# Attention steps in a new order, values of both sequences as one product, gate by token, histogram tables contiguous per tile, low weights split before the ids' copy

## The diff under test

In the order of the source:

- The values of both sequences are one product with 128 columns (each sequence has its tokens, one column of their sum, and zeros up to 64), four matmuls for eight. ScalarE copies each sequence's values to both halves of the partitions: the first to SBUF, the second within PSUM. Heads of the probabilities are 64 wide, padded with ones.
- The gate's product has tokens on the partitions, so that its 16 scores are written into the token's row, and the transposition goes from the row to the table of scores. Rows have three buffers.
- The pooling's two vector operations write and read PSUM where they wrote and read `diff`.
- Each engine's list is in a new order. TensorE before: first half of the scores, transposition of hn, second half, q and k, transposition of hn2, scores' transposition, values, pooling, output, gate, transposition of the output, of the probabilities, projection. After: both halves of the scores, transposition of hn, output, q and k, transposition of the output, of hn2, values, pooling, scores' transposition, projection, gate, transposition of the probabilities. VectorE makes the second sequence's mixed values of tile i in step i, before the softmax's sum, and the keys after the probabilities.
- The one-hot tables have the tile ahead of the value and the experts innermost, so that a tile's operand for the histogram is contiguous. The tables of constants are one for three, in fewer steps.
- The low part of the first expert's weights is split at slots 0, 0, 1 and 3 of the last shared group, two of the pieces ahead of the copy of the ids, where it was at 1, 3, 5 and 7 behind it.

```diff
 REM = C - MAIN
-VR = 2 * WIN + 1
+VR = 2 * SECOND
...
 ROUTE_GROUP, HOT_GROUP, IDS_GROUP = (FIRST_GROUP + SEARCH_GROUPS + n for n in range(3))
 SPREAD = GROUPS
-TABLE_STEPS = 3 * SPREAD + 1 + 10
-
-
+TABLE_STEPS = 3 * SPREAD + 1 + 2 + GROUP
+
+
...
         up_to = sb("up_to", [128, SE, PARTS, GROUP])
-        owned = sb("owned", [128, SETS, SE, HI])
+        owned = sb("owned", [128, SETS, HI, SE])
...
-        row = [sb(f"row{p}", [TT, ROW], scope=att) for p in range(2)]
-        scoreT = [sb(f"scoreT{p}", [EXPERTS, TT], scope=att) for p in range(2)]
...
         pos_lo = sb("pos_lo", [TT, TE], U16, hot)
-        hot_hi = sb("hot_hi", [TT, EXPERTS, HI, TILES], BF16, hot)
-        hot_lo = sb("hot_lo", [TT, EXPERTS, LO, TILES], BF16, hot)
+        hot_hi = sb("hot_hi", [TT, SETS, TILES, HI, SE], BF16, hot)
+        hot_lo = sb("hot_lo", [TT, SETS, TILES, LO, SE], BF16, hot)
         hot.close()
 
         w_hi = [sb(f"w_hi{p}", [128, 2, 2, F_EXP], F32R) for p in range(2)]
...
         ps_pt = [bank[2], bank[3]]
-        ps_pt_both = pair[1][0:2 * WIN, :, 0:3 * SP_].rearrange("p b (a n) -> p b a n", a=3)
+        ps_pt_both = pair[1][0:VR, :, 0:3 * SP_].rearrange("p b (a n) -> p b a n", a=3)
         ps_qk = bank[4][0:HC, 0:4 * TT].rearrange("p (a n) -> p a n", a=4)
-        ps_v = bank[5][0:VR, 0:SEQS * C].rearrange("p (s c) -> p s c", s=SEQS)
-        ps_sct = bank[7][0:TT, 448:448 + EXPERTS]
+        ps_v, ps_v1 = (bank[5][0:VR, s * C:(s + 1) * C] for s in range(SEQS))
+        ps_sct = [bank[0][0:EXPERTS, 372:372 + TT]] * (TILES - 3) + [bank[4][0:EXPERTS, 0:TT]] * 3
         ps_hT = bank[6][0:HC, 0:KC * TT].rearrange("p (k n) -> p k n", k=KC)
         ps_pool = bank[6][0:TT, 256:256 + C]
         ps_o = bank[7][0:SP_, 0:C]
...
-            def exponentials_by_head(t, p):
+            def exponentials_by_head(t, p, heads):
 
                 act.wait_ge(max_ready, 2 * upto(t, -1) + 1)
-                for h in range(HALF):
+                for h in heads:
                     scores = ps_s[0][0:SP_, h * WIN:(h + 1) * WIN]
                     nc.scalar.activation(scores, scores, ACT.Exp, bias=minus_max[p][:, h:h + 1],
                                          accum_out=ssum[p][:, h:h + 1])
...
+                if live(i, 0):
+                    count_ge(act, prob_ready, upto(i, -1))
+                    exponentials_by_head(i, par, range(0, HALF // 2))
                 if live(i, 1):
                     t, p = i + 1, (par + 1) % 2
                     act.wait_ge(hnT_mm, upto(t, 0))
                     count_ge(act, v_mm, upto(t, -2))
-                    for k in range(KC):
-                        ins = nc.scalar.copy(
-                            hnT[p][0:HC, k, :, 0:2 * WIN].rearrange("p s (a m) -> p s a m", a=2),
-                            ps_hT[:, k, :].rearrange("p (s m) -> p s m", s=SEQS)
-                            .unsqueeze(2).to_broadcast([HC, SEQS, 2, WIN]))
-                    ins.then_inc(hnT_ready, 1)
+                    nc.scalar.copy(hnT[p][0:HC, :, :, 0:WIN], ps_hT.rearrange("p k (s m) -> p k s m", s=SEQS)
+                                   ).then_inc(hnT_ready, 1)
                 if live(i, 0):
-                    t, p = i, par
-                    count_ge(act, prob_ready, upto(t, -1))
-                    exponentials_by_head(t, p)
+                    exponentials_by_head(i, par, range(HALF // 2, HALF))
+                    exponentials_at_once(i).then_inc(exp_done, 1)
...
-                if live(i, 1):
-                    t, p = i + 1, (par + 1) % 2
-                    act.wait_ge(v_mm, upto(t, 0))
-                    count_ge(act, vs0_ready, upto(t, -2))
-                    nc.scalar.copy(v_sb[p][:], ps_v[:, 0, :]).then_inc(v_ready, 1)
...
-                if live(i, -2):
-
-                    t, p = i - 2, par
-                    act.wait_ge(gate_mm, upto(t, 0))
-                    count_ge(act, sct_mm, upto(t, -2))
-                    if not (isinstance(t, int) and t < 2):
-                        act.wait_ge(row_stored[p], stored_of(t, p, -2))
-                    nc.scalar.activation(scoreT[p][:], ps_gate[t], ACT.Tanh, scale=0.5).then_inc(gate_tanh, 1)
...
+                if live(i, 1):
+                    t, p = i + 1, (par + 1) % 2
+                    act.wait_ge(v_mm, upto(t, 0))
+                    count_ge(act, vs0_ready, upto(t, -2))
+                    for half in range(2):
+                        ins = nc.scalar.copy(v_sb[p][half * SECOND:(half + 1) * SECOND], ps_v[0:SECOND])
+                    ins.then_inc(v_ready, 1)
...
+                if live(i, 1):
+                    for half in range(2):
+                        ins = nc.scalar.copy(ps_v1[half * SECOND:(half + 1) * SECOND], ps_v[SECOND:VR])
+                    ins.then_inc(v1_ready, 1)
+                if live(i, -3):
+
+                    t, r = i - 3, (i - 3) % ROWS
+                    act.wait_ge(sct_mm, upto(t, 0))
+                    nc.scalar.copy(scoreT[r][:], ps_sct[t]).then_inc(row_ready, 1)
+                if live(i, -2):
+                    t, r = i - 2, (i - 2) % ROWS
+                    act.wait_ge(gate_mm, upto(t, 0))
+                    if t >= ROWS:
+                        act.wait_ge(row_stored[r], stored_of(t))
+                    nc.scalar.activation(row[r][:, C:ROW], ps_gate, ACT.Tanh, scale=0.5).then_inc(gate_tanh, 1)
...
+                tn = i + 1
+                h_in = h_all[:, bass.ds(tn, 1), :].rearrange("p a c -> p (a c)") if live(i, 1) else None
                 if live(i, -2):
                     dve.wait_ge(r_mm, upto(tr, 0))
+                    count_ge(dve, gate_tanh, upto(tr, -1))
                     dve.tensor_tensor(h_out, h_out, ps_r, ALU.add).then_inc(res_seq, 1)
                     dve.wait_ge(res_seq, m + 1)
                     apart(dve)
                     dve.bn_stats(stats2[:, 0:6], h_out).then_inc(res_seq, 1)
+                    variance(stats2, res_seq, m + 2, var2_ready)
+                if live(i, 1):
+                    count_ge(dve, hnT_mm, upto(tn, -2))
+                    dve.wait_ge(rstd1_ready, upto(tn, 0))
+                    normalised(hn[(par + 1) % 2][:], h_in, stats1, rstd1[(par + 1) % 2]).then_inc(hn_ready, 1)
                 if live(i, 0):
                     t, p = i, par
                     dve.wait_ge(s_mm, 2 * upto(t, -1) + 1)
                     count_ge(dve, exp_done, upto(t, -2))
                     greatest(p, 0)
                 if live(i, -2):
-                    variance(stats2, res_seq, m + 2, var2_ready)
-                if live(i, 1):
-
-                    t, p = i + 1, (par + 1) % 2
-                    dve.wait_ge(hnT_ready, upto(t, 0))
-                    dve.tensor_reduce(hnT[p][0:HC, :, :, VR - 1], hnT[p][0:HC, :, :, 0:WIN], AX.X,
-                                      ALU.add).then_inc(hsum_ready, 1)
-                if live(i, -2):
-                    count_ge(dve, hn2T_mm, upto(tr, -2))
-                    if not (isinstance(tr, int) and tr < 2):
-                        dve.wait_ge(row_stored[par], stored_of(tr, par, -2))
+                    count_ge(dve, hn2T_mm, upto(tr, -ROWS))
+                    if tr >= ROWS:
+                        dve.wait_ge(row_stored[tr % ROWS], stored_of(tr))
                     dve.wait_ge(rstd2_ready, upto(tr, 0))
-                    normalised(row[par][:, 0:C], h_out, stats2, rstd2[par]).then_inc(hn2_ready, 1)
+                    normalised(row[tr % ROWS][:, 0:C], h_out, stats2, rstd2[par]).then_inc(hn2_ready, 1)
                 if live(i, 0):
                     dve.wait_ge(s_mm, 2 * upto(i, 0))
                     greatest(par, 1)
                     shifted(i, par)
+
+                    dve.wait_ge(v1_ready, upto(i, 0))
+                    if isinstance(i, int) and i == 0:
+                        dve.wait_ge(mix_out_loaded, 16 * 3)
+                    count_ge(dve, o_mm, upto(i, -2))
+                    scale_values(dve, par, 1, ps_v1).then_inc(vs1_ready, 1)
                 if live(i, 1):
-                    scaled_keys(i + 1, (par + 1) % 2)
+
+                    t, p = i + 1, (par + 1) % 2
+                    dve.wait_ge(hnT_ready, upto(t, 0))
+                    dve.tensor_reduce(hnT[p][0:HC, :, :, WIN], hnT[p][0:HC, :, :, 0:WIN], AX.X,
+                                      ALU.add).then_inc(hsum_ready, 1)
                 if live(i, 0):
 
                     dve.wait_ge(exp_done, upto(i, 0))
@@ -922,43 +926,33 @@
                     dve.reciprocal(ssum[par][:], ssum[par][:]).then_inc(recip_ready, 1)
                     dve.wait_ge(recip_ready, upto(i, 0))
                     count_ge(dve, pt_mm, upto(i, -2))
-                    dve.tensor_tensor(prob[par][:].rearrange("p (b g) m -> p b g m", b=2), ps_s_both,
+                    dve.tensor_tensor(prob[par][:, :, 0:WIN].rearrange("p (b g) m -> p b g m", b=2), ps_s_both,
                                       ssum[par][:].rearrange("p (b g) -> p b g", b=2).unsqueeze(3)
```

(194 more changed lines are left out.)

133 lines of the change are left out of this document (53 added, 80 removed).

## What the kernel has to compute

```python
h = _L0_tok_ref(x, w)                     # softmax over pairs of frames: (64, 62, 192)
h = h + attn(layernorm(h))                # 12 heads of 16; heads mixed by w_l before, by w_w after the softmax
h = h + ffn(layernorm(h))

# attn
attn = einsum('bhnd,bhmd->bhnm', q * SCALE, k)
attn = einsum('bhnm,hg->bgnm', attn, w_l) + b_l
attn = softmax(attn)
attn = einsum('bhnm,hg->bgnm', attn, w_w) + b_w
out = einsum('bhnm,bhmd->bnhd', attn, v) @ w_proj + b_proj

# ffn
scores = sigmoid(x @ gate_weight.T)
topk_score, topk_ids = top_k(scores.T, 496)
xg = x[topk_ids]
out = (silu(xg @ Wg) * (xg @ Wu)) @ Wd * topk_score
y = zeros.at[topk_ids].add(out) + (silu(x @ Ws_g) * (x @ Ws_u)) @ Ws_d
```

## Baseline

| what | before |
|---|---|
| time, median of 3 | 953.81 us (953.42 to 954.03) |
| profiled execution | 951.88 us |
| its span | 950.0 us |
| mean granted clock of TensorE | 0.958 |
| PE (TensorE) busy | 896.6 us, 94% |
| PEld (its weight loads) | 675.4 us, 71% |
| DVE (VectorE) busy | 681.1 us, 72% |
| ACT (ScalarE) busy | 402.9 us, 42% |
| POOL (GpSimd) busy | 478.8 us, 50% |
| chain that ended last | PE 71%, DVE 13%, issue 7%, POOL 3%, DMA 3% |

### One profiled run, no edit

The page is one execution under the profiler, slowest core; times in us unless marked ns, Lnnn a source line. Parts: engine busy times, 40 slices in busy tenths (PEclk is TensorE's granted clock), DMA queues, the critical chain, the costliest instruction groups (busy, mean ns, idle before and its releaser), DMA issues.

```text
span 950.0 us, 16595 instructions
## 1 busy us (share of the span) xinstructions
PE 896.6 (94%) x5220; PEld 675.4 (71%) x5220; DVE 681.1 (72%) x1373; ACT 402.9 (42%) x1162; POOL 478.8 (50%) x395
## 2 busy tenths in 40 slices
PE   3889999999999999988999999899999999999993
PEld 3567667777777777655565457798888889988883
DVE  2688888888888888844776314688788878887862
ACT  1345555555555555432101012554555555545530
POOL 3355555555555555630000005266777767767744
PEclk9799999999999999989999759899999999999996
DMA  3431111111111111000101004655566666555522
GB/s 81 109 86 43 43 42 39 42 43 41 37 41 43 43 42 43 6 11 14 32 20 29 16 1 110 158 122 131 131 162 150 138 151 134 133 130 130 124 21 27
DMA packets 71707, 68.88 MB, mean 73 GB/s; under 512 B 35353, under 2 KB 59674, under 8 KB 71643
## 3 DMA queue, kind: packets, MB, share of 16 engines
q1 hardware_dynamic: 30476, 55.08, 20.8%
q0 software_dynamic: 40960, 12.99, 9.7%
q10 hardware_dynamic: 206, 0.01, 0.0%
HBM read 55.08 MB, written 12.44 MB: 71 GB/s over the span
## 4 chain that ended last, share of the span: by engine, by line
PE 71%; DVE 13%; issue 7%; POOL 3%; DMA 3%; ACT 1%; POOLq 0%; SPq 0%; DVEq 0%
PE bank L1251 50%; PE bank L1557 8%; PE bank L1559 4%; DVE ks L851 3%; PE bank L1498 3%; DVE h_all L937 3%; PE bank L1376 2%; DVE vs L367 1%; DMA raw_in<-in_w_rem 1%; PE bank L1305 1%; PE bank L1510 1%; DMA xp_in<-in_xp 1%; DVE ssum L919 1%; DVE stats L941 1%; DVE diff L934 1%
## 5 line engine op out<-in xcount | busy, mean ns | idle before, releaser
L617 POOL DMA_INDIRECT out_h<-base,idx_s x64 | 143.2, 2238 | 80.6 <-DVE base L1180 45.3
L1557 PE MATMUL bank<-w_down,act_hi 128*124 128x384 f32 x384 | 111.5, 360 | 2.2 <-DVE act_lo L1195 2.2
L783 ACT ACTIVATE silu<-bank 128x496 f32<-128x496 f32 x96 | 56.0, 584 | 133.7 <-PE bank L1251 133.3
L1188 DVE TENSOR_TENSOR act_sh<-silu,bank 128x496 f32<-128x496 f32 x96 | 64.3, 670 | 61.3 <-PE bank L1251 51.5
L598 POOL DMA_INDIRECT xg<-rows_scratch,idx_g x64 | 85.2, 1331 | 32.2 <-issue 28.5
L1559 PE MATMUL bank<-w_down,act_lo 128*124 128x192 f32 x384 | 97.0, 253 | 0.0
L1251 PE MATMUL bank<-ks,qT 97*64 97x372 f32 (+3 forms) x512 | 95.7, 493 | 0.1
L591 POOL COPY idx_g<-idx_all 124x4 int32 (+1 forms) x16 | 16.1, 1004 | 148.0 <-DVE idx_all L1146 133.9
L569 POOL TENSOR_TENSOR ks<-kT,mix_in 96x1488 f32<-96x1488 f32 x32 | 85.5, 2670 | 0.4 <-ACT kT L691 0.4
L1251 PE MATMUL bank<-x_hi,w_hi 128*128 128x496 f32 x192 | 76.6, 399 | 4.1 <-DVE act_sh L1188 4.1
L1251 PE MATMUL bank<-x_hi,w_lo 128*128 128x496 f32 x192 | 75.0, 391 | 0.0
(11 more groups left out here) (168 smaller groups left out, 1968.7 us busy)
## 6 DMA issues: line engine op xcount, KB each, us to landing
raw_in<-in_w_main SPq DMA_DIRECT2D x16, 768.0 KB, 5.6
raw_in<-in_w_rem SPq DMA_DIRECT2D x32, 384.0 KB, 7.4
raw_down<-in_wd SPq DMA_DIRECT2D x16, 576.0 KB, 5.1
xT_in<-in_xT SPq DMA_DIRECT2D x32, 186.0 KB
xp_in<-in_xp SPq DMA_DIRECT2D x32, 186.0 KB
rows_scratch<-row SPq DMA_DIRECT2D x32, 100.8 KB
out_h<-base SPq DMA_DIRECT2D x8, 372.0 KB
xg<-rows_scratch,idx_g POOLq DMA_INDIRECT x64, 4.1
```

The lines of the kernel that those rows point to most:

```text
L617: pool.indirect_dma_start(out=out_rows, out_offset=bass.IndirectOffsetOnAxis(ap=idx_s[p][:, j:j + 1].bitcast(U32), axis=0), in_=yo[p][:, j ...
L1188: dve.tensor_tensor(act_full[f % 2], silu[f % 2][:], ps_u[f % 2][:, 0:CAP], ALU.mult).then_inc(act_ready, 1)
L1557: nc.tensor.matmul(ps_y[j % 2][0:SLOTS, 0:2 * C], act_hi[p][:, f, slots], w_down[p][:, f].rearrange("p a c -> p (a c)"), start=(f == 0), s ...
```

## Timing with the edit

The edit saved 3.6% of the run time.

| what | after |
|---|---|
| time, median of 4 | 917.69 us (914.58 to 921.88) |
| ratio to the kernel before | 0.9636, 95% interval 0.9587 to 0.9685 |
| profiled execution | 914.58 us, span 912.7 us |
| mean granted clock of TensorE | 0.982 |

A forecast was written before the change was run, and what follows sets the result against it. The prediction took TensorE to set the attention stage's pace, with VectorE close behind. Attention 25 us, histogram 18 and weight splits 3 sum to 46 us less, giving 908 us, between 892 and 930.

The forecast's parts named there:

- the histogram: 64 matmuls of 248 bf16 columns: from 27.64 us to 9 (8 to 17 expected to remain), 18 us counted as gain.
- the attention stage: About 30 full tiles: TensorE sets the pace and loses 0.8 to 0.9 us per tile, VectorE follows; 25 us less.
- The one-hot writes: Histogram's table writes keep their size, in runs of eight; slower case, with attention's round trip: three times longer, 965 us, chance 0.05.
- the reading of PSUM: VectorE's pooling step in attention, 1.47 us with both sources in SBUF, gives back about 1 us when reading PSUM.
- The wait for the normalised rows: TensorE's short wait in the attention stage: the new order removes it; no separate size given.
- the earlier splits: Second expert's weights, 13.33 us wait in the chain: splitting the first's low part some 9 us earlier hides most; 3 us.

## Review

### Why the prediction held in its total and missed in its steps

**The time.** The forecast was faster, 908 us with a range of 892 to 930; measured were 917.69 us for 953.6. The main cause of the gain is the histogram. Its 64 matmuls took 27.5 us and take 6.8, which is 20.7 of the 37.3 us by which the span fell. The attention stage gave 13.7 us, and the stretch behind the histogram 4.7. The search and the routing between them took 1.8 us more; the first 24 matmuls there took 5.68 us for 4.00, at a granted clock of 0.70 for 1.00. The total fell into the range although the largest term, the attention stage, came out at little more than half its forecast. With one VectorE operation moved out of the way the kernel took 0.9346 of the kernel before, which is some 891 us here, at the lower edge of the range: TensorE gave up more than forecast, VectorE held most of it back, and the two misses partly cancelled. So the hit is in part luck.

**The histogram: right, somewhat undersized.** The forecast left 9 us for it and counted 18 us of gain. Each matmul fell from 0.43 to 0.11 us for the same 248 columns, once a tile's columns lay side by side and not 64 bytes apart. The layout did it and not the clock: in the old histogram the matmuls took 0.43 us each from start to start in the first 4 us, at a granted clock of 1.00, and the same later at 0.50. The forecast took bf16 at twice the rate of an fp32 row, a factor that no row before the change showed; measured were 2.4 times (248 columns in 0.106 us against 192 in 0.20). With the new tables alone on the old kernel the histogram took 6.79 us, and that kernel was 19.0 us faster than the one before on its chip (ratio 0.9778 to 0.9850). The Trainium skill, "SBUF — State Buffer", the note on cachelines in its section on the DMA port swizzle, says that an access which crosses to another 16-byte line costs extra. The trace agrees: 64 bytes apart, every column lies in another such line, and it cost four times as much. The one-hot writes, which might have become slow in runs of eight elements, took the same 0.49 us for two as before.

**The attention stage: the term that was mis-sized.** The forecast said that TensorE sets the pace, loses 0.8 to 0.9 us a step, that VectorE gives back 1 us and can follow, and that this makes 25 us. Measured were 13.7 us, of which the steps between the first and the last softmax gave 9.0: 11.85 us a step for 12.1. Another 6.2 us fell before the first softmax, which the forecast did not count. They are not surely the change's, since with the new tables alone, and the old attention, the first softmax came at 34.8 us, against 38.4 before and 32.2 after. TensorE could give up even more than forecast: with VectorE out of the way the step is 10.68 us. VectorE did not follow. Its time sum was taken from the old order, in which GpSimd ran beside other operations. In the new order the normalisation of a tile's row for the experts (`row`) starts 0.16 us after GpSimd's mixed values (`vs`) and ends 0.11 us behind them: 2.10 us for 0.38. That is 1.7 us lost where 1.1 us were won, and it holds the step at 11.85 us. With that one operation moved behind the second sequence's mixed values, where GpSimd's operation is over, it took 0.37 us, the step 10.68 us, and the kernel 883.16 us, where the kernel before took 945.8 on that chip. With 0.37 us of extra matmuls in the step of the changed kernel, the step did not grow at all (918.38 us on that same chip); with the row moved as well, the same matmuls cost 0.21 us a step. The last softmax came at 402.9 us with the extra matmuls and at 368.7 with the row moved, so some 34 us in this stage went into one stalled operation (32 by the changed kernel's own trace, in which it came at 400.8).

**What freed the pooling operation: not the reading of PSUM.** The forecast took it that two sources in SBUF made the operation slow, and that reading PSUM gives back about 1 us. It did fall from 1.47 to 0.36 us. But written back through SBUF in the new order it takes 0.358 us too. Before, it stood beside GpSimd's mixed keys (`ks`), which ran from 207.91 to 210.58, and ended at 210.80, 0.22 us after them. In the four tiles of the old kernel in which no `ks` ran beside it, it took 0.36 us, both sources in SBUF. In the new order `ks` is over before it starts, and that alone frees it. Whether PSUM would have freed it in the old order is not tested; that its neighbour, with one source in PSUM, took 0.35 us beside `ks` speaks for it. And while this stall went, another came, at `row`.

The Trainium skill, "SBUF — State Buffer", section "SBUF: two separate sides", gives a reason: VectorE and GpSimd share one pair of ports by an exclusive lock, which a VectorE operation needs if it has two SBUF inputs or runs in a two-port mode, and the one that comes second waits for the whole of the other's instruction. The trace agrees for both: the two-input operation ended 0.22 us behind `ks`, and the one-input `row`, SBUF to SBUF, 0.11 us behind `vs`, though no run shows which mode `row` ran in. It agrees in the negative as well: the sum over `hnT`, one input, took 0.40 us right beside GpSimd's `ks`, and VectorE's mixed values, one input from PSUM, 1.35 us beside `vs` in the kernel with the row moved, for 1.34 in the changed kernel, where `vs` was over by then.

**The wait for the normalised rows.** The forecast said that the new order removes it. It did not: TensorE's weight load idles 0.72 us for `hn` in the changed step, and 0.70 before.

```profile
201.28 0.17 PEld L1305 LDWEIGHTS bank<-ident,hn 124*96 124x96 f32 x2 [0.70 <-DVE hn L839]
```
```profile
194.08 0.17 PEld L1304 LDWEIGHTS bank<-ident,hn 124*96 124x96 f32 x2 [0.72 <-DVE hn L831]
```

The matmuls themselves hardly felt it in either: they begin 0.05 and 0.07 us behind the end of the scores.

**The second expert's weights: no gain shown for the earlier splits.** The forecast read the load's 13.33 us in the chain as a wait and priced the earlier splits at 3 us. The 13.33 us are the transfer; ScalarE waited 2.3 us for it. That wait is 0.2 us now. But it is gone as well with the old splits in the changed kernel, and 0.2 us with the new tables alone in the old one. With the splits put back the ratio to the kernel before was 0.9675 for 0.9636, and the intervals overlap. The 4.7 us behind the histogram are no sure gain either: the same source there took 385.9 us in the changed kernel and 390.6 with the pooling through SBUF, as much as in the kernel before, and 3.6 of those 4.7 us lie in TensorE's wait for the first gather of the experts' tokens, 5.0 us in the one and 8.6 in the other. The granted clock in the group behind the histogram was 0.66 before, 0.76 with the tables alone and 1.00 in the changed kernel; what it gave back there is not separated from that wait.

### What to carry to other kernels

When an order changes, do not carry durations over from the old trace without asking what ran beside them: write down, for each SBUF-to-SBUF operation of VectorE, which GpSimd operation will then be running. A stall that ends when another engine's instruction ends is a property of the order and can be moved behind it, here for some 30 us. And a matmul whose columns are 64 bytes apart is worth a new layout; here the vector operations that wrote the tables, then in runs of eight elements, took no longer.

### What was not expected of the hardware

- TensorE's granted clock fell to 0.58 in the old histogram, while its row in the windows shows it busy for 27.40 of 27.40 us, and it was still 0.66 in the 21.6 us behind. With the contiguous operands it was 1.00 in both. A busy share near one did not keep the clock. Nor did the clock set the pace: each strided matmul took 0.43 us at 1.00 and at 0.50.
- The pace of the old attention step wandered between 11.96 and 12.7 us, with two steps of 13.9 and 14.0 near the end. The changed one is steady: 11.85 us in nearly every step, and 10.68 with the row moved.
